# Transposed token rows and residual, a decay carried by normalised rows, a shorter root and re-placed lists in a fused image-and-text block

## The chip, the cores and the metric

One core of a Trainium2 chip. The metric is the device time of one execution in microseconds (us); of several runs the median is given. Names of engines: PE is TensorE, DVE is VectorE, ACT is ScalarE, POOL is GpSimd, SP issues DMAs.

## What is computed

Sixteen images become 196 tokens of 128 features each. 64 of the features come from a 16x16 patch, and four times 16 from patches of the image shifted left, right, up and down. With 128 text tokens they pass a retention layer and a feed-forward layer in which a router picks one expert of eight:

```python
tok = concat([main, xl, xr, yu, yd], axis=-1)          # 64 + 4 * 16 features
h = layernorm(tok) * ln_g + ln_b                       # (16, 196, 128)
h = concat([h, txt], axis=1)                           # (16, 324, 128)
X = layernorm(h)
q, k, v = xpos(X @ Wq), xpos(X @ Wk), X @ Wv           # xpos: x * cos + rot(x) * sin, per position
k = group_norm(k, gn_weight, gn_bias, 8)               # 8 groups of 16
q = q * sigmoid(q)
scores = einsum("bhsd,bhtd->bhst", q, k)
msr = scores * where(n >= m, 0.9 ** (n - m), 0)        # the decay
h = h + relu(einsum("bhst,bhtd->bhsd", msr, v) + X)
x = layernorm(h)
h = h + sum over experts of (silu(x @ w1.T) * (x @ w3.T) * comb) @ w2.T + gelu(x @ sw1.T) @ sw2.T
```

The decay is split: rows of position m are multiplied by 0.9 ** -m before the sum, and position n's result by 0.9 ** n behind it.

## The kernel before, in words

The program has three stretches. In the first, an image pipeline, each of 16 images passes from its patches to its attention output; in the second the shared feed-forward part (`hidden`, `shared`) runs over eleven groups of up to 512 tokens, while POOL sends 41 tiles of rows to places sorted by expert (`scatter`); in the third 48 tiles of sorted rows pass through their experts.

The pipeline is software-pipelined by hand. Each engine has a function `step(n, at)`, which is written out for n = 0 to 15, and in it a list of what it does in the step, each entry for an image some steps behind: `mix(n - 4, 1)` is the attention output of the middle tile of the image four steps back. The engines meet by semaphores alone: the order of a list is the order of its engine. Behind the sixteen steps each engine has one long written-out list, which finishes images 12 to 15 and mixes in the first groups of the shared part, the routing (`choose`, `count`, `rank`, `slots`) and the first scatters.

What one image does, tile by tile (two tiles of 98 image tokens, one of 128 text tokens):

- PE `patches` (L987) projects the patches in six matmuls. ACT `grid_copy` (L786) moves the result to SBUF with a bias, and `near_copies` (L796) makes four shifted copies of parts of it. PE `tokens` (L1000, L1002) turns them into token rows in PSUM: a matmul of the grid with the constant `select_same` (it transposes, and places the features) and one of the shifted copies with `select_neighbours`, which adds to the first.
- DVE `tok_stats`, `tok_moments`, `tok_eps`, POOL `tok_root` (L512, a power), DVE `tok_offset` (L1550), ACT `tok_apply` (L808), POOL `tok_gain` (L520) and `tok_bias` (L529) make the first layer norm and write `rows`.
- DVE `ln1_stats`, `ln1_moments` and `ln_eps` (L1588), POOL `ln_root` (L542, a power over six columns: three of this image's first norm inside the block, three of the second norm of the image three rounds back), DVE `ln_offset` (L1598), ACT `norm_in` (L741) make `xin`, the normalised rows. PE `turn_xin` (L1018) transposes them, ACT `xin_copy` (L774) copies, PE `qkv` (L1030) projects.
- DVE `rotate` (L1496, L1499) multiplies q and k by the tables `cos` and `sin`, POOL `rotated` (L503) adds the two products, ACT `v_copy` (L695) copies v with the scale 0.9 ** -position (`gamma_neg`).
- The group norm of k: DVE `key_sum` (L1606), `key_mean`, POOL `key_centre` (L550), ACT `key_square` (L765), DVE `key_square_sum`, `key_eps`, `newton` (L1469 to L1480), POOL `key_gain` (L556), `key_norm` (L563), `key_bias` (L569). `newton` takes 1/sqrt of 128x24 numbers in 11 small DVE instructions, each of which waits for the one before it: a bit trick in two, then three rounds of three.
- PE `turn_q`, `turn_k` and ACT `q_heads` (L720), `q_plain` (L713), `k_copy` (L728); PE `states` (L1055), DVE `mask_state` (L1633); PE `scores` (L1074), DVE `mask` (L1512); PE `mix_input` (L1091), which puts the residual X, scaled by the decay, transposed into the accumulator of `mix` by a matmul with a diagonal matrix of 0.9 ** -position (`gamma_neg_diag`), and `mix` (L1097, L1102). ACT `mix_copy` (L705) applies the relu, PE `turn_back` (L1117) transposes, DVE `residual` (L1522) multiplies by 0.9 ** position and adds to `rows`.
- The second norm: DVE `ln2_stats`, `ln2_moments`, the shared `ln_eps`, `ln_root` and `ln_offset`, ACT `norm_out` (L741), PE `turn_normed` (L1128), ACT `normed_copy` (L734), PE `gates` (L1143), DVE `take_logits` (L1642).

The order of PE's step before the change is: scores 2 of n-4, mix_input 1, turn_back 0, qkv 0 of n-2, mix 1, patches with qkv, turn_back and mix 2 between them, turn_q, turn_k and states of n-3, qkv 2, turn_normed of n-5, scores 0 of n-3, tokens of n, gates of n-5, scores 1, mix_input 0, turn_xin of n-1, mix 0.

## Time and profile before

| | us |
|---|---|
| median of 3 runs | 478.73 (477.93 to 480.87) |
| the profiled execution's own time | 479.79 |
| its span, from the first to the last instruction | 477.7 |
| PE busy in the span | 434.8 (91%) |
| DVE busy | 279.4 (58%) |
| ACT busy | 234.7 (49%) |
| POOL busy | 288.3 (60%) |

A busy time is the sum of the stretches in which an engine runs at least one instruction. A share over the whole span hides that the three stretches of the program have different limits, so the views of single stretches say more. PE's instructions overlap one another in the records; the time from one start to the next is what an instruction costs, rather than its length.

### The profile page before, as it was taken

What the parts mean: (1) busy time and instruction counts of PE and PEld (TensorE: products, weight loads), DVE (VectorE), ACT (ScalarE), POOL (GpSimd) and SP (SyncE); (2) the same over time, 40 slices, a digit from 0 to 9 for tenths busy, and PEclk for the clock granted to TensorE, in tenths of its full rate; (3) what the DMA queues carried; (4) which work ended last, traced back from release to release, by engine and by line L of the source; (5) the groups of instructions that cost most, each with busy time, mean ns of one, the idle gap of its engine ahead of it and who ended that gap; (6) DMA issues with size and microseconds to landing.
All of it is one profiled execution on the core that took longest, in us unless ns stands there. A gap on an engine that the chain in (4) does not pass through costs nothing.

```text
span 477.7 us, 12531 instructions
## 1 busy us (share of the span) xinstructions
PE 434.8 (91%) x3774; PEld 353.4 (74%) x3775; DVE 279.4 (58%) x953; ACT 234.7 (49%) x564; POOL 288.3 (60%) x327
## 2 busy tenths in 40 slices
PE   3579999999999989998799999999999999999991
PEld 3446667777776767765566677668999999999990
DVE  1257999999999999999964560011333333333330
ACT  2455576777776668775844633432333233323320
POOL 4356656575666657566452557750677777776771
PEclk9777999999999999999979999999999999999997
DMA  8941002323312232111101237623678888887830
GB/s 310 362 144 52 15 15 75 95 78 102 103 39 79 75 95 80 52 29 52 52 13 39 85 97 243 192 83 91 206 244 256 258 248 269 243 275 243 257 114 0
DMA packets 48498, 64.01 MB, mean 134 GB/s; under 512 B 6278, under 2 KB 37512, under 8 KB 48322
## 3 DMA queue, kind: packets, MB, share of 16 engines
q1 hardware_dynamic: 43778, 54.57, 37.7%
q0 software_dynamic: 4384, 8.06, 5.3%
q10 hardware_dynamic: 288, 0.77, 0.5%
q8 instruction: 26, 0.43, 0.4%
q14 instruction: 22, 0.18, 0.1%
HBM read 49.42 MB, written 12.27 MB: 129 GB/s over the span
## 4 chain that ended last, share of the span: by engine, by line
PE 60%; DVE 12%; ACT 9%; issue 5%; POOL 1%; POOLq 0%; ACTq 0%; DVEq 0%
PE bank L1398 9%; PE quad L1415 9%; PE bank L1228 8%; PE quad L1217 6%; PE quad L1405 4%; PE bank L1405 4%; PE quad L1074 4%; ACT near_sb L796 4%; DVE work L1512 3%; PE bank L1091 2%; PE bank L1030 2%; PE bank L1102 2%; DVE square L1475 2%; DVE rot_b L1499 2%; PE bank L1000 2%
## 5 line engine op out<-in xcount | busy, mean ns | idle before, releaser
L657 POOL DMA_INDIRECT out<-work,token_buf x48 | 49.0, 1021 | 22.0 <-issue 19.2
L648 POOL DMA_INDIRECT work<-base_rows,token_buf x48 | 49.1, 1023 | 17.2 <-issue 16.0
L987 PE MATMUL bank<-x_sb,patch_w_sb 128*128 128x196 f32 x180 | 49.3, 377 | 5.9 <-DMA patch_w_sb<-in_patch_w 5.9
L1512 DVE TENSOR_TENSOR work<-quad,const_sb 98x784 f32<-98x784 f32 (+1 forms) x48 | 50.3, 1048 | 6.6 <-PE quad L1074 4.7
L1415 PE MATMUL quad<-w_sb,x_sb 128*128 x384 | 50.8, 275 | 0.0
L1398 PE MATMUL bank<-row_t,w_sb 128*128 128x128 f32 x384 | 50.8, 275 | 0.0
L604 POOL DMA_INDIRECT sorted_rows<-packed,slot_of x41 | 40.1, 977 | 14.9 <-issue 11.9
L1415 PEld LDWEIGHTS quad<-w_sb,x_sb 128*128 128x128 f32 x384 | 46.7, 192 | 0.2 <-issue 0.2
L945 ACT ACTIVATE row_t<-bank 128x128 f32<-128x128 f32 x48 | 13.3, 278 | 68.0 <-PE bank L1385 68.0
L1398 PEld LDWEIGHTS bank<-row_t,w_sb 128*128 128x128 f32 x384 | 46.7, 192 | 0.0
L1030 PE MATMUL bank<-qkv_w_sb,xin_t 128*128 128x384 f32 x96 | 43.0, 531 | 3.7 <-ACT xin_t L774 2.8
L741 ACT ACTIVATE token_buf<-rows,shift,rstd 128x128 f32<-128x128 f32 x96 | 40.3, 485 | 10.2 <-DVE shift L1598 10.2
L987 PEld LDWEIGHTS bank<-x_sb,patch_w_sb 128*128 128x128 f32 x180 | 32.8, 212 | 14.4 <-DMA patch_w_sb<-in_patch_w 5.6
L952 ACT ACTIVATE x_sb<-bank 128x512 f32<-128x512 f32 x48 | 28.7, 597 | 26.3 <-PE bank L1398 26.3
L503 POOL TENSOR_TENSOR qk<-rot_a,rot_b 128x256 f32<-128x256 f32 x48 | 34.4, 729 | 8.3 <-DVE rot_b L1499 8.3
L542 POOL TENSOR_TENSOR rstd<-var_sb,const_sb 128x6 f32<-128x6 f32 x19 | 25.4, 1339 | 22.8 <-DVE var_sb L1588 22.5
L1913 DVE TENSOR_TENSOR x_sb<-x_sb,bank 128x512 f32<-128x512 f32 x24 | 16.5, 687 | 37.9 <-PE bank L1405 33.0
L1913 DVE TENSOR_TENSOR x_sb<-x_sb,quad 128x512 f32<-128x512 f32 x24 | 16.5, 688 | 37.6 <-PE quad L1405 37.6
L1217 PE MATMUL quad<-normed_t_all,sw_sb 128*128 128x512 f32 (+1 forms) x80 | 34.5, 562 | 0.1
L1814 DVE TENSOR_TENSOR rows<-bank,rows 128x512 f32<-128x512 f32 (+1 forms) x11 | 7.2, 651 | 43.5 <-PE bank L1228 43.0
L1074 PE MATMUL quad<-work,k_t 32*98 32x196 f32 (+1 forms) x384 | 30.7, 388 | 1.8 <-DVE state L1633 1.3
L705 ACT ACTIVATE mix_t<-bank 128x98 f32<-128x98 f32 (+1 forms) x48 | 12.5, 260 | 40.0 <-PE bank L1102 39.5
(153 smaller groups left out, 987.3 us busy)
## 6 DMA issues: line engine op xcount, KB each, us to landing
w_sb<-in_w SPq DMA_DIRECT2D x48, 512.0 KB
x_sb<-in_x SPq DMA_DIRECT2D x15, 588.0 KB, 4.4
token_buf<-sorted_rows SPq DMA_DIRECT2D x48, 66.0 KB
rows<-base_rows SPq DMA_DIRECT2D x10, 256.0 KB, 4.3
base_rows<-rows SPq DMA_DIRECT2D x10, 256.0 KB, 4.0
w_sb<-in_w SPq DMA_DIRECT2D x1, 2048.0 KB, 8.9
base_rows<-rows SPq DMA_DIRECT2D x16, 98.0 KB
base_rows<-rows SPq DMA_DIRECT2D x16, 64.0 KB
```

What stands on the lines that cost most here:

```text
L604: nc.gpsimd.indirect_dma_start(out=sorted_rows, out_offset=bass.IndirectOffsetOnAxis(ap=slot_of[0:w, k:k + 1].bitcast(U32), axis=0), in_=p ...
L648: nc.gpsimd.indirect_dma_start(out=base_c[:, off % 4, :], out_offset=None, in_=base_rows, in_offset=bass.IndirectOffsetOnAxis(ap=id_of(off ...
L657: nc.gpsimd.indirect_dma_start(out=out_rows, out_offset=bass.IndirectOffsetOnAxis(ap=id_of(off), axis=0), in_=fin_c[:, off % 4, :], in_off ...
L741: ins = nc.scalar.activation(dst[:, t, :], rows[:, i * TILES + t, :], ACT.Identity, bias=shift[:, k, t:t + 1], scale=rstd[:, k * TILES + t ...
L987: mm = nc.tensor.matmul(patch_ps(i), patch_w_sb[:, k, :], x_sb[:, i % 3, k, :], start=(k == 0), stop=(k == KC - 1))
L1030: nc.tensor.matmul(qkv_ps, xin_t[:, t, :], qkv_w_sb[:, :], start=True, stop=True).then_inc(s["qkv_done"], 1)
L1074: mm = nc.tensor.matmul(score_ps(t)[:, r, :, :], k_t[rows_of, t, 0:w], q_two[rows_of, t, :, 0:w], start=True, stop=True)
L1217: nc.tensor.matmul(hidden_ps(c, q)[:, 0:n], sw1_sb[:, q * P:(q + 1) * P], normed_t_all[:, c * GROUP * P:c * GROUP * P + n], start=True, st ...
L1228: mm = nc.tensor.matmul(shared_ps[c % 2][0:w, at:at + P], gelu_sb[c % 2][:, q, at:at + w], sw2_sb[:, q, :], start=(q == 0), stop=(q == IC ...
L1398: mm = nc.tensor.matmul(silu_ps[b][:, c * P:(c + 1) * P], w13_sb[:, w, c * P:(c + 1) * P], row_t[:, b, :], start=True, stop=True)
L1415: mm = nc.tensor.matmul(down_ps[b], gated[:, b, c * P:(c + 1) * P], w2_sb[:, bass.ds(e * INNER + c * P, P)], start=(c == 0), stop=(c == IC ...
L1512: nc.vector.tensor_tensor(probs[0:w, t % 2, :, 0:w].rearrange("p (r e) n -> p r e n", e=2), score_ps(t), const("causal")[0:w, 0:w].unsquee ...
```

## The change

Five things change.

1. `tokens`: the grid is transposed by PE's transposition (`is_transpose`, with the identity) instead of multiplied by `select_same`; the second matmul adds to it as before. So that no feature has to be moved, the weights' blocks, the biases and `select_neighbours` are put in another order, and `near_copies` reads other partitions. `mix_input` likewise transposes `xin` with the identity; the matmul with the diagonal goes.
2. The factor 0.9 ** -position enters with the first norm: `ln_root` has a second POOL instruction behind its power, which multiplies the three columns of the first norm by `gamma_neg`. So `xin`, and with it q, k, v and the residual, carry the factor. The tables `cos` and `sin` are multiplied by 0.9 ** position, which takes it out of q and k again; `v_copy` is a plain copy.
3. `newton` has 8 instructions instead of 11: the bit trick in one, one round of four with a cubic correction, one of three.
4. Two constants go (`select_same`, `gamma_neg_diag`), `gamma_neg` moves to the part that is loaded first.
5. The lists of PE, ACT, DVE and POOL are placed anew, in the steps and in the finishing lists behind them. The lists of one step n, before and after (name, image, tile; `newton` with the first and the last of its instructions):

```text
PE before    scores n-4,2  mix_input n-4,1  turn_back n-4,0  qkv n-2,0  mix n-4,1  patches n,0
             mix_input n-4,2  patches n,1  qkv n-2,1  patches n,2  turn_back n-4,1  mix n-4,2
             patches n,3  turn_q n-3  patches n,4  turn_back n-4,2  patches n,5  turn_k n-3
             states n-3  qkv n-2,2  turn_normed n-5  scores n-3,0  tokens n  gates n-5
             scores n-3,1  mix_input n-3,0  turn_xin n-1  mix n-3,0
PE after     tokens n-1  mix n-4,0  turn_xin n-2  scores n-4,2  mix_input n-4,1  qkv n-2,0
             turn_back n-4,0  mix n-4,1  patches n,0  mix_input n-4,2  patches n,1
             turn_back n-4,1  patches n,2  qkv n-2,1  mix n-4,2  patches n,3  turn_q n-3
             turn_back n-4,2  patches n,4  qkv n-2,2  turn_k n-3  states n-3  turn_normed n-5
             patches n,5  scores n-3,0  gates n-5  scores n-3,1  mix_input n-3,0
ACT before   v_copy n-3,2  mix_copy n-4,0  xin_copy n-2  tok_apply n-1  mix_copy n-4,1
             v_copy n-2,0  norm_out n-5  mix_copy n-4,2  v_copy n-2,1  q_heads n-3 (two)
             q_plain n-3  grid_copy n  k_copy n-3  near_copies n  normed_copy n-5  norm_in n-1
             key_square n-2
ACT after    near_copies n-1  norm_in n-2  key_square n-3  mix_copy n-4,0  xin_copy n-2
             tok_apply n-1  mix_copy n-4,1  v_copy n-2,0  norm_out n-5  mix_copy n-4,2
             v_copy n-2,1  q_heads n-3  q_plain n-3  q_heads n-3  k_copy n-3  v_copy n-2,2
             normed_copy n-5  grid_copy n
DVE before   tok_offset n-1  newton n-3,1-5  rotate n-2,0  newton n-3,6  residual n-4,0
             mask n-4,2  newton n-3,7-10  residual n-4,1  rotate n-2,1  ln1_stats n-1
             ln1_moments n-1  residual n-4,2  ln2_stats n-4  ln2_moments n-4  ln_eps n-1
             mask_state n-3  rotate n-2,2  mask n-3,0  ln_offset n-1  key_sum n-2  key_mean n-2
             tok_stats n  take_logits n-5  tok_moments n  mask n-3,1  tok_eps n
             key_square_sum n-2  key_eps n-2  newton n-2,0
DVE after    mask n-3,0  key_sum n-2  ln_offset n-1  take_logits n-5  key_mean n-2  mask n-3,1
             tok_stats n  tok_moments n  tok_eps n  key_square_sum n-2  key_eps n-2
             newton n-2,0  tok_offset n  newton n-2,1-3  residual n-3,0  newton n-2,4
             rotate n-1,0  newton n-2,5  mask n-3,2  newton n-2,6-7  rotate n-1,1
             residual n-3,1  ln1_stats n  residual n-3,2  ln1_moments n  ln2_stats n-3
             rotate n-1,2  mask_state n-2  ln2_moments n-3  ln_eps n
POOL before  ln_root n-1  rotated n-2,2  key_centre n-2  tok_root n  tok_gain n  key_gain n-2
             tok_bias n  key_norm n-2  key_bias n-2  rotated n-1,0  rotated n-1,1
POOL after   key_norm n-3  key_bias n-3  rotated n-2,0-2  ln_root n-1  key_centre n-2
             tok_root n  tok_gain n  key_gain n-2  tok_bias n
```

Much of this moves the point at which a list is cut into steps: the lists go round. What changes in the round itself: on PE turn_normed and qkv 2 pass ahead of the sixth patch matmul, and gates and scores 1 ahead of tokens; on ACT norm_in, key_square, k_copy and normed_copy change places with grid_copy and near_copies, which now follow one another at the end; on DVE all of newton lies in one step, beside rotate, residual and mask, tok_offset follows at once, and ln_offset stands behind key_sum; on POOL the three `rotated` stand together ahead of ln_root. In the finishing lists the routing's first `choose` stands ahead of mask 1 of image 13 on DVE (before: behind residual 2 of image 13), and `hidden` of the first 512 tokens stands earlier among the scores on PE.

The diff, cut to its core (the lists of the steps stand above, the finishing lists and the new order of the weights' blocks are left out):

```diff
 CONST_LAYOUT = [
-    ("identity", P), ("select_same", P), ("select_neighbours", 4 * HD), ("minus_half", 2),
+    ("identity", P), ("select_neighbours", 4 * HD), ("minus_half", 2), ("gamma_neg", TILES),
     ("causal", P), ("block_diag", P), ("before", P), ("ones", P), ("cos", TILES * P), ("sin", TILES * P),
-    ("gamma_neg", TILES), ("gamma_pos", TILES), ("gamma_neg_diag", TILES * P), ("head_of_two", 2),
+    ("gamma_pos", TILES), ("head_of_two", 2),
     ("descending", EXPERTS), ("tile_start", SLOT_TILES),
     ("region", EXPERTS),
...
-        NEWTON = 11
+        NEWTON = 8
...
                                         const("minus_half")[:, 0:1].broadcast_to([P, 2 * TILES]),
-                                        ALU.pow).then_inc(s["ln_rstd_s"], 1)
+                                        ALU.pow).then_inc(s["ln_root_s"], 1)
+                pool.wait_ge(s["ln_root_s"], a + 1)
+                nc.gpsimd.tensor_tensor(rstd[:, 0:TILES], rstd[:, 0:TILES], const("gamma_neg"),
+                                        ALU.mult).then_inc(s["ln_rstd_s"], 1)
...
-                                     ACT.Identity,
-                                     scale=const("gamma_neg")[:, t:t + 1]).then_inc(s["v_done"], 1)
+                                     ACT.Copy).then_inc(s["v_done"], 1)
...
-                        (96, (0, GRID), (0, GRID), (0, GRID - 1), (1, GRID), 96),
-                        (0, (1, GRID), (0, GRID - 1), (0, GRID), (0, GRID), 64),
+                        (96, (0, GRID), (0, GRID), (0, GRID - 1), (1, GRID), 64),
+                        (0, (1, GRID), (0, GRID - 1), (0, GRID), (0, GRID), 96),
...
-                    nc.tensor.matmul(tok_ps(i)[0:HALF, t, :], grid_sb[:, i % 2, at:at + HALF],
-                                     const("select_same"), start=True, stop=False)
+                    nc.tensor.matmul(tok_ps(i)[0:HALF, t, :], grid_sb[:, i % 2, at:at + HALF], ident,
+                                     start=True, stop=False, is_transpose=True)
...
-                diag = const("gamma_neg_diag")[0:w, t * P:t * P + w]
-                nc.tensor.matmul(mix_ps[:, 0:w], xin[0:w, i % 3, t, :], diag, start=True, stop=False)
+                nc.tensor.matmul(mix_ps[:, 0:w], xin[0:w, i % 3, t, :], ident[0:w, 0:w],
+                                 start=True, stop=False, is_transpose=True)
...
-                bits = y.bitcast(I32)
                 for k in range(lo, hi):
                     if k > 0:
                         dve.wait_ge(s["newton_k"], NEWTON * i + k)
                     else:
                         dve.wait_ge(s["k_vars"], i + 1)
                     if k == 0:
-                        ins = nc.vector.tensor_scalar(bits, v.bitcast(I32), 1, None, ALU.logical_shift_right)
-                    elif k == 1:
-                        ins = nc.vector.tensor_scalar(bits, bits, -1.0, float(0x5f3759df), ALU.mult, ALU.add)
-                    elif k % 3 == 2:
+                        ins = nc.vector.tensor_scalar(y.bitcast(I32), v.bitcast(I32), -0.5, float(0x5f3759df),
+                                                      ALU.mult, ALU.add)
+                    elif k == 1 or k == 5:
                         ins = nc.vector.tensor_tensor(y2, y, y, ALU.mult)
-                    elif k % 3 == 0:
-                        ins = nc.vector.scalar_tensor_tensor(out=y2, in0=y2, scalar=-0.5, in1=v,
+                    elif k == 2:
+                        ins = nc.vector.tensor_tensor(y2, y2, v, ALU.mult)
+                    elif k == 3:
+                        ins = nc.vector.scalar_tensor_tensor(out=y2, in0=y2, scalar=-10.0 / 3.0, in1=y2,
+                                                             op0=ALU.add, op1=ALU.mult)
+                    elif k == 4:
+                        ins = nc.vector.scalar_tensor_tensor(out=y, in0=y2, scalar=5.0, in1=y,
+                                                             op0=ALU.add, op1=ALU.mult)
+                    elif k == 6:
+                        ins = nc.vector.scalar_tensor_tensor(out=y2, in0=y2, scalar=-0.5 * 0.375 ** 3, in1=v,
                                                              op0=ALU.mult, op1=ALU.mult)
                     else:
-                        if k == NEWTON - 1 and i > 0:
+                        if i > 0:
                             dve.wait_ge(s["k_norm_s"], i)
-                        ins = nc.vector.scalar_tensor_tensor(
-                            out=rstd[:, cols] if k == NEWTON - 1 else y, in0=y2, scalar=1.5, in1=y,
-                            op0=ALU.add, op1=ALU.mult)
+                        ins = nc.vector.scalar_tensor_tensor(out=rstd[:, cols], in0=y2, scalar=1.5 * 0.375, in1=y,
+                                                             op0=ALU.add, op1=ALU.mult)
...
+        pos = np.arange(a, a + w, dtype=np.float64)
         for name, table in (("cos", cos), ("sin", sin)):
             lo = CONST_AT[name][0] + t * P
-            c[:w, lo:lo + P] = table[a:a + w]
-        pos = np.arange(a, a + w, dtype=np.float64)
+            c[:w, lo:lo + P] = table[a:a + w] * GAMMA ** pos[:, None]
         c[:w, CONST_AT["gamma_neg"][0] + t] = GAMMA ** -pos
         c[:w, CONST_AT["gamma_pos"][0] + t] = GAMMA ** pos
-        lo = CONST_AT["gamma_neg_diag"][0] + t * P
-        c[:w, lo:lo + w] = np.diag(GAMMA ** -pos)
 
     put("head_of_two", i[:, None] % 32 // HD == np.arange(2)[None, :])
```

## Rows read from the trace of the kernel before

**Rows 1.** The page's 40 slices: busy tenths of DVE, PE's granted clock in tenths.
```profile
DVE  1257999999999999999964560011333333333330
...
PEclk9777999999999999999979999999999999999997
```

**Rows 2.** Windows of ten steps (tokens of images 5 to 15), their last line.
```profile
sum 138.73, PE 132.26 PEld 98.09 DVE 129.46 ACT 99.26 POOL 87.26; mean PE 13.23 PEld 9.81 DVE 12.95 ACT 9.93 POOL 8.73
```

**Rows 3.** Timeline of PE in one step: start, us, line, operation, count, [idle before].
```profile
129.84 0.46 PE L1091 MATMUL bank<-const_sb,token_buf 98*128 98x98 f32 x2
130.14 0.49 PE L1018 MATMUL bank<-const_sb,token_buf 128*128 128x128 f32 x3
...
131.98 0.27 PE L1117 MATMUL bank<-const_sb,mix_t 128*98 128x128 f32 x1
132.10 0.86 PE L1030 MATMUL bank<-qkv_w_sb,xin_t 128*128 128x384 f32 x2
...
140.60 0.59 PE L1074 MATMUL quad<-work,k_t 32*98 32x196 f32 x8
141.62 0.46 PE L1000 MATMUL bank<-const_sb,grid_sb 128*98 128x128 f32 x2 [0.43 <-ACT near_sb L796]
141.92 0.31 PE L1002 MATMUL bank<-const_sb,near_sb 128*98 128x64 f32 x2
...
142.46 0.79 PE L1143 MATMUL bank<-par_sb,normed_t_all 128*128 128x8 f32 x6
```

**Rows 4.** Timeline of DVE in the same step, the same columns.
```profile
127.55 0.98 DVE L1512 TENSOR_TENSOR work<-quad,const_sb 98x784 f32<-98x784 f32 x1
...
128.55 0.55 DVE L1606 TENSOR_REDUCE gn_sum<-qk 128x24 f32<-128x384 f32 x1
...
132.34 0.18 DVE L1475 SCALAR_TENSOR_TENSOR square<-square,var_sb 128x24 f32<-128x24 f32 x1
132.56 0.18 DVE L1480 SCALAR_TENSOR_TENSOR guess<-square,guess 128x24 f32<-128x24 f32 x1
...
133.67 0.73 DVE L1475 SCALAR_TENSOR_TENSOR square<-square,var_sb 128x24 f32<-128x24 f32 x1
```

**Rows 5.** Timeline of POOL in the same step.
```profile
133.50 0.86 POOL L556 TENSOR_TENSOR k_cent<-k_cent,par_sb 128x384 f32<-128x384 f32 x1
...
140.18 1.34 POOL L542 TENSOR_TENSOR rstd<-var_sb,const_sb 128x6 f32<-128x6 f32 x1 [0.40 <-DVE var_sb L1588]
```

**Rows 6.** Windows behind the last tokens: stretch, us, busy of each engine, PEclk.
```profile
211.49:240.00 28.51, 24.41 (x249) 16.87 (x250) 26.67 (x92) 18.72 (x45) 15.67 (x20) 0.99 0.16 43
240.00:270.00 30.00, 28.83 (x249) 18.83 (x248) 16.39 (x59) 16.31 (x33) 11.86 (x12) 0.90 0.14 39
...
290.00:330.00 40.00, 40.00 (x247) 30.43 (x246) 4.15 (x6) 12.84 (x24) 21.65 (x23) 1.00 0.49 156
```

**Rows 7.** Timeline of POOL at the end of the shared part.
```profile
331.71 0.53 POOL L665 MEMSET work<- 128x512 f32 x1 [13.36 <-PE bank L1228]
```

**Rows 8.** Groups of POOL by shape: count | busy us, mean ns | idle before.
```profile
L512 POOL TENSOR_TENSOR tok_rstd<-tok_var,const_sb 98x2 f32<-98x2 f32 x16 | 11.3, 708 | 22.4 <-DVE tok_var L1542 22.4
L520 POOL TENSOR_TENSOR tok_scaled<-tok_norm,par_sb 98x256 f32<-98x256 f32 x16 | 10.2, 639 | 18.9 <-ACT tok_norm L808 18.9
```

**Rows 9.** Timeline of ACT in the step of rows 3 to 5.
```profile
128.69 1.26 ACT L741 ACTIVATE token_buf<-rows,shift,rstd 128x128 f32<-128x128 f32 x3 [0.35 <-DVE shift L1598]
...
139.06 0.44 ACT L786 ACTIVATE grid_sb<-bank,par_sb 128x196 f32<-128x196 f32 x1
...
139.91 1.66 ACT L796 ACTIVATE near_sb<-bank,par_sb 32x182 f32<-32x182 f32 x4
141.59 0.44 ACT L734 ACTIVATE normed_t_all<-bank 128x324 f32<-128x324 f32 x1
```

**Rows 10.** The page's costliest groups: one of PE.
```profile
L987 PE MATMUL bank<-x_sb,patch_w_sb 128*128 128x196 f32 x180 | 49.3, 377 | 5.9 <-DMA patch_w_sb<-in_patch_w 5.9
```

**Rows 11.** Timeline of PE in the filling of the pipeline.
```profile
22.29 0.90 PE L1018 MATMUL bank<-const_sb,token_buf 128*128 128x128 f32 x3 [2.07 <-ACT token_buf L741]
```

More of the change, by code:

```diff
@@ L812, in step @@
             def step(n, at):
+                if at(1):
+                    near_copies(n - 1)
+                if at(2):
+                    norm_in(n - 2)
                 if at(3):
-                    v_copy(n - 3, 2)
+                    key_square(n - 3)
                 if at(4):
@@ L1147, in step @@
             def step(n, at):
+                if at(1):
+                    tokens(n - 1)
+                if at(4):
+                    mix(n - 4, 0)
+                if at(2):
+                    turn_xin(n - 2)
                 if at(4):
@@ L1815, in add_base @@
                                         ALU.add).then_inc(s["base_done"], 1)
[L1817 to L1833 removed]
             key_sum(14)
             mask(13, 0)
+            take_logits(11)
+            key_mean(14)
             ln_offset(15)
[L1837 to L1838 removed]
+            choose(0, 0, SOME)
             mask(13, 1)
```

345 lines of the change are left out of this document (161 added, 184 removed).

## The prediction

> **What bounds the kernel now.** I first read the page's 40 slices [rows 1], to split the span: DVE is at 9 tenths from slice 5 to slice 20 (a slice is 477.7 / 40 = 11.94 us, so 48 to 239 us), falls off behind it and is nearly idle from slice 25 on: the image pipeline is one regime, the rest another. The clock stands at 9 or more but for slices 2 to 4, where the pipeline fills, slice 21 and the last. Then the windows of ten steps [rows 2]: 138.73 us for ten images, 13.87 us each, in which PE is busy for 13.23 and DVE for 12.95, ACT for 9.93 and POOL for 8.73. Two engines are full at once, with 0.64 and 0.92 us of gaps. Then the timeline of one step, engine by engine [rows 3 to 5]. On PE the only long gap is ahead of `tokens`, 0.43 us behind ACT's `near_copies` [rows 3]. On DVE one small instruction of `newton`, 0.18 us at 132.34, takes 0.73 us at 133.67 [rows 4], while POOL's `key_gain` runs from 133.50 to 134.36 [rows 5]: 0.55 us lost per image. So the step is a ring through PE, DVE and ACT that is hardly longer than the two fullest engines: to shorten it, PE and DVE must both lose work, and this change takes work from both.
>
> Behind the last `tokens` (211.49), DVE is still the fuller one until 240 (26.67 of 28.51 us), then PE is full (28.83 of 30.00, but at a clock of 0.90), and from 290 to 330 it is busy for the whole 40.00 us [rows 6]. POOL has sent its last rows 13.36 us before the shared part ends [rows 7], so the scatters set nothing there, and what the pipeline saves is passed on to the end: from 240 on the time is PE's work.
>
> **The change, part by part.**
>
> *Transpositions on PE.* A matmul of these fp32 tiles is two passes, a transposition one: `mix_input` shows x2 and 0.30 us to the next start (129.84 to 130.14), `tokens`' grid x2 and 0.30 (141.62 to 141.92), while `turn_back` is x1 and 0.12 (131.98 to 132.10), `turn_xin` x3 and 0.49 [rows 3], so 0.12 to 0.16 each. Five passes go per image (two in `tokens`, three in `mix_input`), at 0.14 to 0.18 each: 0.70 to 0.90, I take 0.80. PE's busy time falls from 13.23 to 12.43. For the transposition that adds with a second matmul behind it there is no row; it is a transposition like the others to PE, and I price it so.
>
> By the Trainium skill ("TensorE: Matmul & The Clock Gate", Part 4: PE-mode transpose) a transposition doesn't count as PE-busy for the clock in the way a matmul does. By that rule five more of an image's passes would count for less, and the clock could fall where it holds now. By the rows the clock stays at 9 tenths or more through the pipeline [rows 1] though each image has fifteen transpositions already (five times three tiles), and the sum below goes by them; by the rule it would be rival C, 490 or more.
>
> *Newton on DVE.* Three of eleven chained instructions go; the pitch of the chain is 0.22 us (132.34 to 132.56) [rows 4]: 0.66 per image. With other entries between them some of the remaining waits are covered as well (a further 0.0 to 0.3, taken as 0.1). DVE's 12.95 becomes 12.2, with the 0.55 us stall left in. That stall can go or grow: the seven instructions of `newton` that read two SBUF operands now stand beside POOL's `tok_gain` (0.64 [rows 8]) and `key_gain` (0.86 [rows 5]). With both hit in full it is 1.50 instead of 0.55, with none 0. I leave it where it is.
>
> *The second POOL instruction behind the root.* A multiplication over 3 columns has no row. From above it is bounded by the power over two columns, 0.71 us, from below by nothing; on a line through `tok_gain` (256 columns, 0.639 [rows 8]) and `key_gain` (384 columns, 0.86 [rows 5]) three columns cost 0.2, which I take as the kind is the same. POOL has the room (8.73 of 13.87), but DVE's `ln_offset` waits for it. New on DVE there are `mask` 0 (0.98) and `key_sum` (0.55) [rows 4] between `ln_eps` and `ln_offset`: some 1.5 us of cover, against 1.34 [rows 5] + 0.2 + three hand-overs of 0.05 to 0.1, together 1.75. So a new wait of 0.25 us (0.05 to 0.8), with `take_logits`, `key_mean` and `mask` 1 queued behind it on DVE, `norm_in` behind it on ACT, and PE's scores 2 waiting for `mask` 1.
>
> *ACT.* `v_copy` loses its scale; ACT is busy for 9.93 of 13.87 us, so whatever it saves is nothing on the path. The order matters more. `grid_copy` and `near_copies` stand last, behind `normed_copy`, and `norm_in` directly behind them. The ring through them, from one `tokens` to the next: PE up to the end of turn_normed, that is 12.43 less what stands behind it in the step (a patch pass pair of about 0.38 [rows 10], two scores of 0.59, gates 0.79, `mix_input` 0.12 [rows 3], together 2.5), 9.95; then on ACT `normed_copy` 0.44, `grid_copy` 0.44, `near_copies` 1.66 [rows 9], 2.55; four hand-overs, 0.25; and `turn_xin`, which now has only `tokens` and `mix` 0 (1.0 us) ahead of it while `norm_in` takes 1.26 [rows 9], 0.3. Sum 13.05 us.
>
> *The step.* PE asks for 12.43, DVE for 12.2 + 0.25 + some 0.5 of small gaps = 12.95, the ring for 13.05. I take 13.05 against 13.87: 0.8 us per image, 8.0 for the ten of rows 2.
>
> *Filling.* Three steps' length lies in slices 4 to 6, ahead of the ten, with DVE at 7 to 9 tenths [rows 1]; I give them half the gain, three times 0.4 = 1.2. Against it, `ln_eps` of image 1 now stands behind the third `rotate` of image 0, and PE waits for the first `norm_in`s already (2.07 us at 22.29 [rows 11]): 1.0 lost. The smaller constants change nothing, as that wait is for ACT and not for a DMA. Together -0.2 (-2 to +2).
>
> *Finishing.* Eleven `mix_input`s remain behind 211.49: 11 x 0.18 = 2.0 of PE's work. DVE's `newton` of three images is shorter, 3 x 0.75 = 2.2, which counts until 240 where DVE is the fuller; the first `choose` now has `hidden`, scores and `qkv` of PE beside it. The clock of 0.90 in 240 to 270 [rows 6] means some 6 us at the lower level (1.2 of 2.4 GHz), worth 3 us. I expect half of the last two, so 2.0 + 2.6 = 4.6, less 1.1 for the entries that PE moves into the stretch where DVE leads and that it would have done anyway: 3.5 (0 to 8).
>
> *Sum* against the profiled execution's own 479.79: -8.0 - 0.2 - 3.5 = -11.7, 468.1. The median of the runs shown is 478.73, 1.06 less than the profiled one, so 467.0.
>
> **The rivals.**
>
> *The stall grows (B).* `tok_gain` starts when `tok_apply` is done, about when the fifth instruction of `newton` is due, and `key_gain` follows it; if POOL is first each time, DVE loses 0.95 more per image and the 0.25 at `ln_offset` may be 0.5. For it: the one stall in rows 4. Against it: `newton` has fewer such instructions, and DVE may be first. Step 13.6 to 13.9, sum -0 to -3 in the pipeline and -3 behind it: 472 to 476.
>
> *The clock falls (C), the other side.* With 0.80 us less matmul work in a step and a wait of 0.6 ahead of `tokens`, the clock falls there, where transpositions and the 8-column gates follow the wait. A transposition at the lower level is what 22.29 shows, 0.90 for three against 0.49 [rows 3, 11]. The stretch of 240 to 270 lost 3 us by such a fall; once per image, that is +2.2 per step on balance, 22 over the ten: 490 or more. It decides from about one fall in four images on (0.8 against 3 us). Against it: slices 5 to 20 at 9 tenths [rows 1] with PE waiting 0.64 us per image, which grows little.
>
> *The lists meet better (D).* The stall goes and the root's wait is hidden; the step comes down to PE's own 12.43 + 0.15: -13 in the ten steps, -1.5 in the filling, -5 behind: 459.
>
> *It doesn't do what it says (E)*: the transposition takes two passes all the same. Rows 3 show x1 for four kinds of fp32 transposition, so it has no chance of its own; it would leave PE at 13.23 and the step at 13.6 or more, the time of B.
>
> **How the numbers follow.** Forecast (463 to 472) 0.60; B 0.18; C 0.05; D 0.17. The range 458 to 476 leaves out C, a quarter of D and a part of B, some 0.15. A difference of 1% (4.8 us) is about what a measurement of this kernel can tell from none. Faster by more than that: the forecast, D and half of B, 0.86; within it: the rest of B, 0.09; slower: C, 0.05.
>
> **What would show it.** In the changed profile: x1 in `tokens` and `mix_input`, PE's busy time per step at 12.4; the start of `tokens` every 13.05 us; one `newton` instruction of 0.6 to 0.8 us beside `tok_gain` or `key_gain`; DVE idle for about 0.25 us ahead of `ln_offset`, with POOL's power and a multiplication of 0.2 us as what it waits for; PE idle ahead of `turn_xin`; the clock at 1.00 in the steps. The forecast is wrong if the step is above 13.5 or below 12.7, if the clock in it is under 0.97, or if the finishing gives back what the steps gain.

## The result, and the profile after

The changed kernel takes 473.92 us (median of 4 runs, 471.31 to 477.25) against 478.33 beside it: a ratio of 0.9898, interval 0.9856 to 0.9941. In six more runs it takes 473.20 (471.02 to 476.56), a ratio of 0.9869 (0.9832 to 0.9907). So it gains 4.4 to 5.9 us of the 11.7 forecast: the sign was right, the size was not, though 473.92 lies in the range. Ratios here leave out runs that were marked as disturbed; medians are over all runs.

The profiled execution took 477.25 us, the longest of the four; its span is 475.4 against 477.7. Three stretches are compared from here on: the filling, up to the sixth `tokens`; the ten steps from there to the sixteenth `tokens`; and the finishing, behind it. PE's granted clock is given as a share of 2.4 GHz: the lower of its two levels, 1.2 GHz, reads 0.50 (the changed kernel's from 50 to 54 us), and a value between 0.50 and 1.00 is the mean of a stretch that has both. The 40 slices, DVE and PE's clock, as in [rows 1]:

```profile
DVE  1236799999979998999665551011333333333330
...
PEclk9977799999989999999789999999999999999997
```

The clock is low in slices 3 to 5 (24 to 59 us), again in slice 12, in slices 20 and 21 and in the last; before it was low in slices 2 to 4, 21 and the last. Windows from the first `tokens` to the fifth, step by step (us, busy of each engine, PEclk, DMA share, GB/s), of the kernel before, then of the changed one:

```profile
12.65:31.65 19.00, 12.82 (x50) 9.34 (x50) 6.79 (x34) 8.09 (x20) 8.19 (x11) 0.73 0.79 261
31.65:45.63 13.98, 10.79 (x49) 7.68 (x50) 10.49 (x37) 7.83 (x19) 9.34 (x12) 0.76 0.30 105
45.63:59.07 13.44, 12.41 (x127) 8.84 (x127) 12.38 (x49) 8.39 (x22) 8.13 (x12) 1.00 0.05 15
```

```profile
12.83:34.23 21.40, 13.23 (x46) 10.30 (x46) 7.18 (x34) 8.06 (x21) 9.12 (x13) 0.84 0.70 228
34.23:48.24 14.01, 11.00 (x56) 7.78 (x57) 9.09 (x37) 7.78 (x20) 8.92 (x13) 0.76 0.23 75
48.24:64.02 15.78, 14.42 (x122) 9.98 (x122) 11.75 (x46) 8.18 (x23) 8.92 (x12) 0.78 0.08 25
```

The first row is 2.40 us longer after, the last 2.34: in the last PE is busy for 14.42 us instead of 12.41, with fewer instructions, at a clock of 0.78 instead of 1.00. The 2.40 of the first row do not show in its clock (0.84 against 0.73). The sixth `tokens` starts at 77.28 instead of 72.76. Then the ten steps; two of the windows and the last line, which answers [rows 2]:

```profile
116.55:129.62 13.07, 12.41 (x129) 8.93 (x129) 12.17 (x47) 9.87 (x27) 8.95 (x13) 1.00 0.35 101
129.62:144.22 14.60, 14.17 (x131) 9.83 (x131) 11.96 (x47) 9.91 (x27) 8.92 (x13) 0.88 0.24 60
...
sum 132.68, PE 126.91 PEld 91.17 DVE 121.62 ACT 98.95 POOL 89.53; mean PE 12.69 PEld 9.12 DVE 12.16 ACT 9.89 POOL 8.95
```

Eight of the ten last 13.07 to 13.10 us, one 13.38, and one 14.60, in which the clock fell and PE's busy time rose by 1.5 to 1.8. Ten steps take 132.68 instead of 138.73. Behind them, against [rows 6]:

```profile
209.96:240.00 30.04, 25.50 (x229) 15.89 (x228) 25.22 (x88) 15.97 (x42) 16.09 (x21) 0.89 0.15 41
240.00:270.00 30.00, 29.34 (x263) 19.65 (x264) 17.89 (x61) 16.65 (x35) 13.99 (x16) 0.94 0.18 52
290.00:330.00 40.00, 39.34 (x246) 30.14 (x244) 4.43 (x7) 12.42 (x25) 20.10 (x22) 1.00 0.49 154
```

Here the clock is down to 0.89 in the first row, where it was 0.99, and at 0.94 in the second, where it was 0.90. From the sixteenth `tokens` to the end of the span it is 265.4 us against 266.2. The three stretches add up: +4.5 in the filling, -6.0 in the steps, -0.8 behind them, -2.3 in the span.

The wait of PE for the first `norm_in`s is as it was in [rows 11], and POOL still idles ahead of its last rows as in [rows 7]; the timelines of PE and of POOL:

```profile
22.94 0.90 PE L1025 MATMUL bank<-const_sb,token_buf 128*128 128x128 f32 x3 [2.01 <-ACT token_buf L747]
```

```profile
329.10 0.52 POOL L672 MEMSET work<- 128x512 f32 x1 [13.43 <-PE bank L1236]
```

One step of the changed kernel, to be read beside [rows 3 to 5]: PE, DVE, POOL (start, us, line, operation, [idle before]).

```profile
128.79 0.59 PE L1081 MATMUL quad<-work,k_t 32*98 32x196 f32 x8 [0.55 <-DVE work L1528]
129.48 0.30 PE L1097 MATMUL bank<-const_sb,token_buf 98*128 98x98 f32 x1
129.62 0.27 PE L1007 MATMUL bank<-const_sb,grid_sb 128*98 128x128 f32 x1
129.73 0.30 PE L1009 MATMUL bank<-const_sb,near_sb 128*98 128x64 f32 x2
```

```profile
120.94 0.78 DVE L1482 TENSOR_TENSOR square<-guess 128x24 f32<-128x24 f32 x1
...
127.76 0.97 DVE L1528 TENSOR_TENSOR work<-quad,const_sb 98x784 f32<-98x784 f32 x1 [0.31 <-PE quad L1081]
128.65 0.54 DVE L1622 TENSOR_REDUCE gn_sum<-qk 128x24 f32<-128x384 f32 x1
129.17 0.17 DVE L1614 SCALAR_TENSOR_TENSOR shift<-meanvar,rstd 128x6 f32<-128x6 f32 x1
```

```profile
120.19 0.66 POOL L520 TENSOR_TENSOR tok_scaled<-tok_norm,par_sb 98x256 f32<-98x256 f32 x1 [1.11 <-ACT tok_norm L814]
120.82 0.86 POOL L559 TENSOR_TENSOR k_cent<-k_cent,par_sb 128x384 f32<-128x384 f32 x1
...
127.53 1.34 POOL L542 TENSOR_TENSOR rstd<-var_sb,const_sb 128x6 f32<-128x6 f32 x1 [0.15 <-DVE var_sb L1604]
128.95 0.19 POOL L546 TENSOR_TENSOR rstd<-rstd,const_sb 128x3 f32<-128x3 f32 x1
```

`tokens` and `mix_input` are x1, 0.11 and 0.14 us to the next start. A `newton` instruction still takes 0.78 beside `key_gain`. The new multiplication on POOL takes 0.19, and `ln_offset` follows `key_sum` with no wait. PE's one gap of the step is at scores 1, 0.55 us for `mask` 0, and `mask` 0 itself started 0.31 late, for scores 0.

### The profile page after: what moved, and what is told of

Its sections match the earlier page's. It is cut to its first block and busy times, and to the rows that moved or that the text cites. A ratio compares the mean times of both kernels' runs of the same rounds, so it can differ in the third digit from the quotient of the medians.

```text
span 475.4 us, 12340 instructions
## 1 busy us (share of the span) xinstructions
PE 430.8 (91%) x3694; PEld 345.9 (73%) x3695; DVE 266.9 (56%) x905; ACT 231.1 (49%) x562; POOL 292.0 (61%) x346
## 5 line engine op out<-in xcount | busy, mean ns | idle before, releaser
L994 PE MATMUL bank<-x_sb,patch_w_sb 128*128 128x196 f32 x180 | 50.3, 382 | 6.1 <-DMA patch_w_sb<-in_patch_w 6.1
L1037 PE MATMUL bank<-qkv_w_sb,xin_t 128*128 128x384 f32 x96 | 44.9, 553 | 2.7 <-ACT xin_t L780 1.4
L1081 PE MATMUL quad<-work,k_t 32*98 32x196 f32 (+1 forms) x384 | 32.2, 406 | 8.0 <-DVE work L1528 7.1
```

Of the source, the lines that this page charges most:

```text
L994: mm = nc.tensor.matmul(patch_ps(i), patch_w_sb[:, k, :], x_sb[:, i % 3, k, :], start=(k == 0), stop=(k == KC - 1))
L1037: nc.tensor.matmul(qkv_ps, xin_t[:, t, :], qkv_w_sb[:, :], start=True, stop=True).then_inc(s["qkv_done"], 1)
```

## The experiments

The theory after the result: the plain steps gained what was forecast, and the clock took the rest, perhaps since PE, with less work and the same waits, drops to the lower level longer and in more places. The rivals: the new order of the lists costs the filling its 4.5 us whatever the clock; the transpositions, of which there are more, let the clock fall; the stall of `newton` beside POOL's `key_gain` still holds the step.

**The same kernel again, and the lists apart from the edits.** `after_again` is the changed kernel unchanged.

> The changed kernel once more, as the base for the others on the same chip. If the losses in the filling and the finishing belong to its order (theory 1: new waits of PE, and the clock that falls behind them), the sixth tokens starts again at 76 to 78 us and the sixteenth at 208 to 210, and the ratio is 0.985 to 0.992. If they were an accident of the one profiled execution (theory 2), the sixth starts at 73 to 74 and the ratio is 0.975 to 0.98.

Measured: 473.20 us, mean clock 0.951 to 0.965 (before in the same runs 0.968 to 0.973 in sixteen of seventeen). The 14.60 us step came at the same place, the sixth `tokens` at 76.59 and the sixteenth at 209.27. These are the numbers of the first theory, but not yet its cause, the order.

`old_lists` keeps edits 1 to 4 and puts the lists of before back, for example on PE:

```diff
-                if at(1):
-                    tokens(n - 1)
...
+                    scores(n - 3, 0)
+                if at(0):
+                    tokens(n)
```

> The arithmetic of the change (transpositions, carried decay, eight Newton operations) with the lists of before. Theory 1 (the new lists cost the filling): the sixth tokens starts at 72 to 73 us as before, the step is 13.1 to 13.5, mean clock 0.965 or more, ratio 0.983 to 0.990. Theory 3 (transpositions count for less with the clock): mean clock 0.955 or less, with falls within the ten steps, ratio 0.99 or more. Theory 4 (what the steps gained is the lists' alone): step 13.6 or more, ratio above 0.993.

Measured: 477.97 us, 0.9979 (0.9962 to 0.9997). A plain step is 13.51 us instead of 13.69 to 13.88, so the edits alone are worth 0.2 to 0.4 per image in the old order, and 0.42 more comes from the new order. The sixth `tokens` starts at 71.48, 1.3 us earlier than before. But two steps take 15.21 and 14.77 at 0.89 and 0.88, and the ten take 138.25 against 138.73: the first sign that the clock takes back what PE saves.

**The order of the filling.** `fill_order` puts the order of before back in the first steps alone (`ln_eps` ahead of the third `rotate`, `ln_root` ahead of the third `rotated`, `ln_offset` first, the third `v_copy` behind `near_copies`):

```diff
             def step(n, at):
+                if n in (2, 3):
+                    ln_offset(n - 1)
                 if at(3):
...
+                if n in (1, 2):
+                    ln_eps(n)
                 if at(1):
```

> The changed kernel with the order of before in its first steps alone: in steps 1 to 3 ln_eps ahead of the third rotate, ln_root ahead of the third rotated, ln_offset first, the third v_copy behind near_copies. Theory 1: the third tokens at 32 instead of 34.2, the sixth at 73 to 74.5 instead of 77.3, the time 2.5 to 4 us below the changed kernel's. If the filling's loss is the clock alone and not the order, or if the finishing takes it back: within 1 us of the changed kernel.

Measured: 471.07 us (467.94 to 474.86), 0.9838 (0.9791 to 0.9884). Sixth `tokens` at 72.38, the sixteenth at 203.51: 131.13 for the ten steps with no fall in them. But the clock is 0.81 from 203.51 to 240 in this execution, and the finishing takes 265.6. It is 2.1 us below the changed kernel, where 2.5 to 4 was expected, and the interval overlaps that one's (0.9832 to 0.9907), so no gain over it is shown.

**The order of the finishing.** `finish_order` puts back the three places of the routing and of `hidden`:

```diff
             scores(14, 0)
-            hidden(0, 1)
             mix_input(14, 0)
...
             mix(14, 0)
+            hidden(0, 1)
...
-            choose(0, 0, SOME)
             mask(13, 1)
```

> The changed kernel with choose of the first batch behind residual 2 of image 13 again, slots behind mask 0 of image 14, and the second hidden behind mix 0 of image 14. Theory 1: the waits of 1.2 and 1.9 us on PE at 224 and 240 us shrink or go, the clock from 210 to 238 us is 0.95 or more instead of 0.88, the time 1.5 to 3.5 us below the changed kernel's. If DVE sets that stretch whatever the order: within 1 us.

Measured: 477.82 us (470.55 to 478.89), 0.9861 (0.9804 to 0.9918), mean clock from 0.942 to 0.982. No gain over the changed kernel can be told from that. The clock fell in two of its ten steps, which took 14.62 and 15.95 us and hold no edit. Its filling, instruction for instruction that of the changed kernel, is worth a look; its windows:

```profile
12.21:32.64 20.43, 11.84 (x46) 9.29 (x46) 7.19 (x34) 8.06 (x21) 9.13 (x13) 0.75 0.75 250
32.64:46.40 13.76, 10.82 (x57) 7.72 (x58) 8.98 (x37) 7.78 (x20) 8.92 (x13) 0.75 0.24 83
46.40:59.44 13.04, 11.54 (x122) 8.13 (x122) 12.20 (x45) 8.32 (x23) 8.92 (x12) 1.00 0.08 25
```

The third row took 15.78 us at 0.78 in the changed kernel and takes 13.04 at 1.00 here: one list, two clocks, 2.7 us. The sixth `tokens` starts at 72.69, with `fill_order` at 72.38. So the new order costs the filling about 0.3 us at this clock. Against the kernel before it costs nothing: 72.69 and 72.76, with clock rows of 0.75, 0.75, 1.00 and 0.73, 0.76, 1.00. The first row is still 1.43 us longer than before, which the next rows make good.

**The transposition alone.** `two_pass` computes the same by plain matmuls with the identity, in the changed lists:

```diff
-                                     start=True, stop=False, is_transpose=True)
+                                     start=True, stop=False)
...
-                                 start=True, stop=False, is_transpose=True)
+                                 start=True, stop=False)
```

> The changed kernel with the grid of tokens and the input of mix multiplied by the identity in two passes again, instead of transposed; all else as changed. What the transpositions are worth in the new lists: PE's busy time per step up by 0.7 from 12.5, the step from 13.09 to 13.2 to 13.6, as most of it falls into PE's wait of 0.55 us ahead of scores 1. For the clock: if five transpositions more per image, or a PE that is emptier by 0.7 us, are what lets it fall within the steps (theory C), no fall there and a mean of 0.965 to 0.973 over the executions, as before, and a time of 472 to 476; if the clock falls because of the order of the lists, falls in the steps and means of 0.944 to 0.965 as in the changed kernel, and 476 to 480.

Measured: 490.35 us, 1.0236 (1.0205 to 1.0267), slower than before. Two windows of its steps and the DVE and POOL timelines:

```profile
105.28:119.69 14.41, 13.47 (x138) 9.87 (x136) 12.93 (x47) 9.93 (x27) 8.92 (x13) 1.00 0.24 59
119.69:134.10 14.41, 13.25 (x136) 9.64 (x134) 12.93 (x47) 9.91 (x27) 8.91 (x13) 1.00 0.30 84
```

```profile
123.68 1.40 DVE L1489 SCALAR_TENSOR_TENSOR guess<-square,guess 128x24 f32<-128x24 f32 x1
```

```profile
123.58 0.64 POOL L520 TENSOR_TENSOR tok_scaled<-tok_norm,par_sb 98x256 f32<-98x256 f32 x1 [1.11 <-ACT tok_norm L814]
124.18 0.86 POOL L559 TENSOR_TENSOR k_cent<-k_cent,par_sb 128x384 f32<-128x384 f32 x1
```

PE's busy time is 0.82 above the changed kernel's (13.47 and 13.25 against 12.66 and 12.42, the two kinds of step alternate): the price forecast for the passes. The step, though, is longer by 1.32 (14.41 against 13.09), because `newton` now starts an instruction beside `tok_gain` and stays shut out until `key_gain` ends, 1.40 instead of 0.18. That is the mechanism of rival B, in the same lists with PE 0.8 us longer. It is read from the trace; no run takes the stall out of `two_pass`, so how much of the 1.32 us it makes is not shown. The Trainium skill ("SBUF — State Buffer", SBUF: two separate sides) has DVE and POOL share a port pair that one instruction holds to its end. The trace agrees, and shows DVE passed over between two POOL instructions that follow one another.

For the clock the run has half of each expectation: no fall in the ten steps, but a mean of 0.956 to 0.962 over the six runs, as low as in the changed kernel, with 0.63 from 19.06 to 34.09 us and 0.81 from 240 to 270. So giving PE its passes back, and taking the transpositions away, did not bring the clock back outside the steps.

**Does the clock make the difference?** Three kernels add idle matmuls (identity by identity, into a bank that is overwritten; nothing reads them) to `fill_order`: `warm_matmul` two ahead of the gates of each step, `warm_transposed` four transpositions there instead, `warm_filling` the two, and more in the first steps:

```diff
+            def fill_wait(k, ps):
+                for _ in range(k):
+                    nc.tensor.matmul(ps[:, 3 * P:4 * P], ident, ident, start=True, stop=True)
...
+                if i + 5 < STEPS:
+                    fill_wait(2, bank[3])
...
+                if n in (1, 2, 3):
+                    fill_wait(6, quad[:, 0, :])
                 if at(1):
                     tokens(n - 1)
```

> fill_order with two matmuls of the identity with itself per step (two passes each, some 0.5 us, their result unused, in a part of PSUM that nobody reads) ahead of gates, into the time in which PE waits for mask 0 before scores 1. Theory C: PE's wait of 0.55 us goes, the step stays at 13.05 to 13.25, no execution has falls within the steps, the mean clock rises by 0.005 or more over that of fill_order (0.951 to 0.968), the time is 468 to 471. If the falls have nothing to do with what PE does in the steps: clock and time as fill_order, or 2 us more.

> The same with four transpositions of the identity per step instead of the two matmuls: the same time on PE, but of the other kind. If it is the kind that counts (transpositions count for less with the clock), the mean clock stays at 0.951 to 0.968 with falls within the steps, as in fill_order; if it is the empty time alone, it is as with the matmuls.

> warm_matmul with six such matmuls more ahead of tokens of images 0, 1 and 2 and of turn_xin of image 0 and two ahead of turn_xin of image 1, where PE waits 2.0 to 2.8 us. If the filling is slow because the clock falls behind these waits: no or fewer stretches at the lower level before 60 us (17 us of them in fill_order), the sixth tokens at 69 to 71 us instead of 72.4, the time 1 to 3 us below warm_matmul. If the filling is bound by the chain through ACT, DVE and POOL: the clock is up and the sixth tokens at 72 to 73 us all the same.

Measured: 473.46 (467.44 to 474.83), ratio 0.9854 (0.9814 to 0.9895); 469.16, 0.9803 (0.9775 to 0.9832); 467.75, 0.9781 (0.9747 to 0.9815). In the profiles of all three the steps take 13.07 to 13.10 us but for one of 13.4, with no fall; but `fill_order` had none either, and `warm_matmul` cannot be told from it by time (468 to 471 was expected). Without work for the filling it still loses: the sixth `tokens` at 76.04 and 75.86, where the same list started it at 72.38 in `fill_order`. With it, 70.82 in this execution; its first windows:

```profile
12.68:31.12 18.44, 12.73 (x82) 10.58 (x83) 7.65 (x35) 7.82 (x21) 9.10 (x13) 1.00 0.77 257
31.12:44.51 13.39, 9.13 (x60) 6.23 (x61) 10.40 (x37) 9.00 (x23) 8.84 (x12) 1.00 0.31 111
44.51:57.57 13.06, 11.49 (x122) 8.13 (x122) 12.22 (x45) 7.34 (x21) 8.93 (x12) 1.00 0.05 14
```

1.00 throughout, and PE is busy for less time although it does more. Idle transpositions did no worse than idle matmuls (mean clock 0.964 to 0.972 against 0.953 to 0.973). The rule of the Trainium skill that a transposition doesn't count as PE-busy in the same way ("TensorE: Matmul & The Clock Gate", Part 4: PE-mode transpose), which the prediction weighed as a case of rival C, isn't borne out by these two. Nor do they refute it: in the profiles the falls within steps stand only in kernels that have the five transpositions more and no idle work in their steps.

**Controls.** `warm_after` puts the same idle work into the changed kernel with its own filling; `before_warm` puts that of the filling into the kernel before:

```diff
+                if n == 0:
+                    pe.wait_ge(s["const_in"], 16)
+                if n in (0, 1, 2):
+                    fill_wait(6, quad[:, 0, :])
                 if at(0):
...
+                if n in (1, 2):
+                    fill_wait(6 if n == 1 else 2, quad[:, 0, :])
                 if at(1):
```

> The changed kernel with its own lists, order of the filling included, plus the idle matmuls in the filling and ahead of the gates. If the filling's lost 4.5 us are the clock's alone: sixth tokens at 71 to 72.5 us (changed kernel 77.28), mean clock .975 or more, 467 to 469 us. If the new order of the filling costs 2 us or more of its own: sixth tokens at 73 or later and 469.5 to 471 us.

> The kernel before with the same idle matmuls in its filling alone. If the filling before also pays for the clock (12.65 to 45.63 us stood at .73 to .76): no low stretch there, sixth tokens 1.5 to 2 us ahead of 72.76, 475.5 to 477.5 us. If the clock's loss belongs to the changed kernel only: within 1 us of the kernel before.

Measured: 470.70 us, 0.9828 (0.9791 to 0.9865), the sixth `tokens` at 71.15 (77.28 without); the total misses its 467 to 469, as the clock is 0.80 from 206 to 240 in this execution and the finishing takes 266.3. And 475.78 us, 0.9934 (0.9910 to 0.9957), the sixth `tokens` at 70.72 (72.76 without): in these executions the kernel before paid 2.0 us for its clock too, the changed one 6.1 (5.4 if counted from the first `tokens`, which started 0.68 us apart).

**The finishing, and the steps without idle work.** `warm_finish` is `warm_filling` with idle matmuls at two waits of the finishing. `warm_ends` is `warm_finish` without those ahead of the gates, so with none in the steps:

```diff
+            fill_wait(4, bank[1])
             turn_xin(15)
...
             scores(14, 0)
+            fill_wait(6, bank[1])
             hidden(0, 1)
```

> As warm_filling, with 4 idle matmuls ahead of turn_xin 15 and 6 ahead of hidden 0,1 in the finishing. If the finishing's remaining loss is the clock: no low stretch behind 225 us, 0 to 1.5 us less than warm_filling. If the finishing waits for data whatever the clock: the same as warm_filling within 0.7 us.

> As warm_finish without the idle matmuls ahead of the gates: none in the steps. If the steps keep their clock without them: 13.09 us per step, and within 1 us of warm_finish (465.5). If the steps need them: at least one step of 14.5 us or more by a fall of the clock, and 467 to 469 us.

Measured: 465.48 us (464.82 to 468.81), 0.9731 (0.9704 to 0.9759), 2.3 us below `warm_filling` where at most 1.5 was expected; the intervals overlap. Its profiled execution took 468.81, since the clock fell in its filling all the same, and the sixth `tokens` started at 74.83:

```profile
31.15:44.55 13.40, 9.14 (x60) 6.23 (x61) 10.42 (x36) 9.00 (x23) 8.85 (x12) 1.00 0.33 111
44.55:58.89 14.34, 12.98 (x123) 8.89 (x124) 11.72 (x46) 7.29 (x21) 8.92 (x12) 0.88 0.04 13
58.89:74.83 15.94, 15.74 (x134) 11.22 (x133) 11.94 (x47) 9.96 (x27) 8.94 (x13) 0.79 0.20 56
```

`warm_filling` has the same list there. Up to 45.6 us PE starts the same instructions in both executions within 0.05 us of each other, and from 46.5 to 48.5 the clock is 0.50 in one and 1.00 in the other. So PE's own work ahead of this fall doesn't tell whether it comes. Of the seven profiled executions with idle work in the filling, four start the sixth `tokens` at 70.7 to 71.7 and three (`warm_finish`, `warm_ends` and, below, `no_stall`) at 74.5 to 74.8. Of the six without it among the kernels with the changed steps and transpositions, two start it at 72.4 and 72.7 and four at 75.9 to 77.3.

The windows of `warm_finish` behind the sixteenth `tokens`, and then those of `before_warm`, which also kept its clock there:

```profile
206.09:240.00 33.91, 31.90 (x316) 20.50 (x315) 30.60 (x107) 21.20 (x52) 20.30 (x26) 1.00 0.14 39
240.00:270.00 30.00, 29.42 (x243) 21.44 (x243) 17.55 (x60) 14.32 (x30) 13.84 (x16) 1.00 0.24 70
```

```profile
209.33:240.00 30.67, 25.88 (x276) 17.59 (x276) 28.65 (x100) 20.72 (x48) 16.54 (x21) 1.00 0.14 40
240.00:270.00 30.00, 28.60 (x251) 20.08 (x252) 17.10 (x63) 15.93 (x34) 14.27 (x14) 1.00 0.18 55
```

Spans of 466.9 and 473.3 leave 260.8 us from there to the end against 264.0: -3.2 at one clock, where the forecast had -3.5. In the finishing idle work held the clock each time: `warm_finish`, `warm_ends` and, below, `stall_ends` take 260.6 to 260.9, the nine other executions of kernels with the changed steps and transpositions 262.2 to 266.9. `warm_ends` takes 470.59 (466.31 to 473.90), 0.9791 (0.9754 to 0.9829), outside the 467 to 469 expected, with two falls in its steps:

```profile
74.54:89.14 14.60, 14.17 (x131) 9.83 (x131) 11.97 (x47) 9.91 (x27) 8.91 (x13) 0.88 0.16 42
...
181.04:196.99 15.95, 15.52 (x131) 11.00 (x131) 11.69 (x47) 9.76 (x27) 8.91 (x13) 0.79 0.17 49
```

A fall costs a step 1.5 to 2.9 us.

**The stall of newton.** `no_stall` (on `warm_filling`) and `stall_ends` (on `warm_ends`) put the last three instructions of `newton` behind `mask` 2, so that none stands beside `key_gain`:

```diff
-                if at(2):
-                    newton(n - 2, 5, 6)
...
-                    newton(n - 2, 6, 8)
+                    newton(n - 2, 5, 8)
```

> As warm_filling, with the last three Newton steps of the root placed behind mask 2, so that none of them runs beside POOL's key_gain. If the stall of 0.6 us is on the chain that sets the step: step 12.7 to 12.9 us instead of 13.09 and 463 to 465 us. If the ring of scores and mask sets the step: 13.05 to 13.15 and the time of warm_filling.

> As warm_ends, with the last three Newton steps behind mask 2, so that none stands beside key_gain. If the stall of 0.6 us is on the ring: step 12.5 to 12.9 us, 3 to 8 us less than warm_ends. If the ring goes by scores 0, mask 0 and scores 1 and the stall lies beside it: step 13.0 to 13.1 and the time of warm_ends within 1.5 us.

Measured: `no_stall` 467.89 us, 0.9777 (0.9752 to 0.9802), step 12.98 to 13.00. With the idle matmuls PE was busy for up to 13.04 of 13.10 us in `warm_filling`, so this could not tell the two apart. `stall_ends` has no such work in its steps: 463.93 us (463.54 to 469.49), 0.9717 (0.9677 to 0.9758), the lowest median of all, though its interval overlaps that of `warm_finish`. The last line of its ten windows, a line of PE and two of DVE:

```profile
sum 129.89, PE 124.52 PEld 90.63 DVE 118.25 ACT 98.67 POOL 89.62; mean PE 12.45 PEld 9.06 DVE 11.83 ACT 9.87 POOL 8.96
```

```profile
122.84 0.59 PE L1090 MATMUL quad<-work,k_t 32*98 32x196 f32 x8 [0.55 <-DVE work L1548]
```

```profile
116.21 0.25 DVE L1502 TENSOR_TENSOR square<-guess 128x24 f32<-128x24 f32 x1
...
121.81 0.98 DVE L1548 TENSOR_TENSOR work<-quad,const_sb 98x784 f32<-98x784 f32 x1 [0.31 <-PE quad L1090]
```

The stall is gone (0.25 instead of 0.78), DVE's busy time is down to 11.83, and the step is 12.99: 0.1 gained, no more. The gap of 0.55 at scores 1 is as it was, and so is the 0.31 ahead of `mask` 0. 12.45 of PE's work and that gap are 13.00, the step. So by the waits the ring of scores 0, `mask` 0 and scores 1, through PE's list, sets it, as the second half of the expectation had it; no run moves `mask` 0 to test it. The total went beyond that half's 1.5 us: 6.7 us less than `warm_ends`, of which the ten plain steps explain 1.0. In its profile the clock fell in no step (mean 0.987, `warm_ends` 0.972); whether the missing stall had a part in that stays open.

## Why the prediction was wrong in size

The step that failed is that the sum let the clock fall no further than before in any stretch; only rival C (0.05) had it fall, and there once per image. In the profiled pair 9.4 of the 11.7 us went missing: 4.7 in the filling, 2.7 in the finishing, 2.0 in the ten steps. All but 1.1 to 1.6 of that comes back where the clocks are about equal. By the prediction's own steps:

- *Transpositions, 0.80 us of PE per image*: 0.82 (`two_pass`), and x1 as read from the other transpositions. Right, though [rows 3] show two kinds of them, not four.
- *Newton, 0.76 of DVE*: DVE's busy time fell from 12.95 to 12.16 a step, 0.79. Right, but DVE isn't what sets the step.
- *POOL's multiplication, 0.2*: 0.19. The new wait of 0.25 ahead of `ln_offset` didn't come, since `mask` 0 in front of it is itself late by 0.31.
- *The step, 13.05*: 13.07 to 13.10. Right in size and for another reason than given: the gap isn't ahead of `turn_xin` behind `near_copies`, but at scores 1 behind `mask` 0. That the ring through ACT came to 13.05 was luck; `stall_ends` shows PE's list with that gap.
- *Ten steps, -8.0*: -6.0 in the profile; -7.4 without a fall of the clock (131.28 in `warm_filling`), of which 1.3 to 1.4 are one step that took 14.75 before at full clock and takes 13.4 now. What made that one long stays open; the forecast's 13.87 is a mean that has it in, and the other nine took 13.78.
- *Filling, -0.2 (bounds -2 to +2)*: +4.5 in the profile, outside its bounds, and the largest part of the failure. It was summed from the order of instructions, and the clock was left as it stood. With the clock about as before (`finish_order`, the same list: 72.69 against 72.76) it is -0.1, and with idle work in both (`warm_after` 71.15, `before_warm` 70.72) +0.4, which is near the forecast.
- *Finishing, -3.5 (0 to 8)*: -0.8 in the profile, -3.2 with the clock up in both. Here the prediction even counted on the clock to give half of 3 us back; instead it fell in one more stretch. Twelve `mix_input`s stand there, not eleven.

At about equal clock the three terms are -0.1 to +0.4, -7.3 (131.28 against 138.61) and -3.2, together -10.1 to -10.6 of the -11.7 forecast. The medians of `warm_finish` and `before_warm`, 465.48 and 475.78, differ by 10.3 and their fastest runs by 8.5, with more idle work in the first. What went missing in the changed kernel is the clock: its mean is 0.944 to 0.965 over ten runs where before it was mostly 0.968 to 0.973.

Rival B was priced as a growing stall in the changed lists; there the stall came out as forecast (0.78) and nearly free, and B's full form only showed in `two_pass`. Rival C had the right mechanism and the wrong place: the prediction asked whether the clock falls in every step, where [rows 1] hold 9 tenths, and not whether the falls that already stood in slices 2 to 4 and 21 would grow. It fell there, in slices 5 and 20 as well, and in one step of ten. Rival D's 459 needed the step at 12.6; without the stall it is 12.99.

Shown is that the lost time is the clock's: one list takes 15.78 us at 0.78 and 13.04 at 1.00, and idle work on PE gives the time back in the finishing of all three kernels that have it there (one profile each), in the filling of four profiles of seven. Not settled is why the clock falls, and whether less work on PE is the reason: the changed kernel and `finish_order` run one filling list and lose 2.7 us in one and nothing in the other, `two_pass` has PE's work back and a clock as low, and a kernel's executions differ by up to 8 us (`finish_order`: 470.55 at a mean of 0.982, 478.89 at 0.942).

## What to carry to other kernels

Where the clock row of a profile dips, price an edit of its lists twice: once as busy time, and once by what the dip does if it lasts one slice longer; on this kernel that second term took half of the gain. Compare two kernels at equal clock, and in more than one profile, before judging an order of instructions. A few idle matmuls at the long waits make that comparison where they hold the clock. Those of the filling gained 0.7% in the kernel before; with those of the steps and the finishing, and the old order of the first steps, the changed kernel went from 473.20 to 465.48. And an idle time on the second fullest engine is worth testing by taking it away before it is called a bound: 0.55 us of DVE's stall was worth 0.1 per step.

## What was not expected of the hardware

- A fall of the clock within a step, to a mean of 0.88 or 0.79, makes it 14.60 or 15.95 us long instead of 13.09. `old_lists` saves 0.2 to 0.4 us in a plain step, has two falls, and ends 0.2% from where it began.
- The clock can differ behind the same work: `warm_filling` and `warm_finish` agree in PE's instructions to 0.05 us up to 45.6 us, and then one is granted 0.50 and the other 1.00.
- A DVE instruction of 0.18 us took 1.40 because two POOL instructions, 0.64 and 0.86 long, followed one another: it wasn't let in between them.
